# Pool asks for a group of four gathers only once the last group but one has landed

## The diff under test

Before group n, Pool also waits for the semaphore on which the gathers of group n - 2 count their landing: each of the four adds 16, so a buffer's semaphore is 64 higher with every group in it. The gathers, their order, their buffers and all other engines' programs are unchanged.

```diff
@@ -716,6 +716,7 @@
     LAST = NT * HALVES - 1
+    AHEAD = 2
 
     def run(step):
@@ -780,6 +781,8 @@
                 if n >= GROUPS:
                     wait(pool, "up_done", n + 1 - GROUPS)
+                if n >= AHEAD:
+                    pool.wait_ge(row_in[(n - AHEAD) % GROUPS], ((n - AHEAD) // GROUPS + 1) * 64)
                 if n == 6:
                     wait(pool, "amat_done", NM)
```

## The computation

```python
x = x + cross_attention(layernorm(x), ctx)         # x: 2 x 2048 x 512
x = x + ffn(layernorm(x))

def ffn(x):                                        # 8 heads, 128 x 128 = 16384 experts
    q = batchnorm(x @ w_q)
    sim = einsum('pbnhd,hkpd->pbnhk', q, keys)     # two sets of 128 scores a head
    sx, ix = top_k(sim[0], 8); sy, iy = top_k(sim[1], 8)
    scores, pk = top_k(sx[..., :, None] + sy[..., None, :], 8)   # of the 64 pairs
    indices = take_along_axis(ix * 128 + iy, pk)   # 8 heads x 8 = 64 experts a token
    wd, wu = down_embed[indices], up_embed[indices]
    h = gelu(einsum('bnd,bnhkd->bnhk', x, wd))
    return einsum('bnhk,bnhkd->bnd', softmax(scores) * h, wu)
```

## Where the time went without the edit

| | before |
|---|---|
| median of 3 runs | 3569.82 us (3569.14 to 3571.76) |
| profiled execution, its time | 3572.84 us |
| profiled execution, its span | 3571.0 us |
| TensorE busy | 2939.4 us (82%) |
| VectorE busy | 2390.2 us (67%) |
| ScalarE busy | 1818.0 us (51%) |
| Pool busy | 2139.4 us (60%) |
| gathers' queue (q0) | 294912 packets, 1073.87 MB, 79.0% of 16 engines' span |
| instruction queues (q8, q14) | 82 packets, 1.34 MB and 115 packets, 0.94 MB |

### One profiled run, no edit

One profiled execution on the slowest core, in us unless ns is written; L12 is line 12 of the kernel. 1 busy time (PEld: TensorE's weight loads), 2 busy tenths in 40 slices (PEclk: granted clock), 3 DMA queues, 4 the chain that ended last, 5 costly groups with the idle time before them and its releaser, 6 DMA issues.

```text
span 3571.0 us, 36102 instructions
## 1 busy us (share of the span) xinstructions
PE 2939.4 (82%) x10310; PEld 1428.9 (40%) x10310; DVE 2390.2 (67%) x5229; ACT 1818.0 (51%) x5592; POOL 2139.4 (60%) x2224
## 2 busy tenths in 40 slices
PE   8999996887788787878868887788887787787877
PEld 6777673333333333333323333333333333333333
DVE  6888354766666676767757766666676676676675
ACT  3555213555555455545545555555555454454555
POOL 2555304666666666666666666666666666666665
PEclk9999997998898899998889998999998989999988
DMA  6222006999999999999999999999999999999998
GB/s 219 74 69 67 16 25 251 358 362 368 371 362 364 368 359 366 363 378 365 358 361 365 364 366 363 363 359 363 366 363 369 371 359 366 368 358 364 365 358 318
DMA packets 324861, 1133.07 MB, mean 317 GB/s; under 512 B 36331, under 2 KB 36971, under 8 KB 324024
## 3 DMA queue, kind: packets, MB, share of 16 engines
q0 software_dynamic: 294912, 1073.87, 79.0%
q1 hardware_dynamic: 29088, 56.41, 4.4%
q10 hardware_dynamic: 664, 0.50, 0.1%
HBM read 1113.87 MB, written 16.78 MB: 317 GB/s over the span
## 4 chain that ended last, share of the span: by engine, by line
PE 30%; another core or an unknown queue 16%; ACT 14%; DVE 13%; issue 13%; DMA 0%; POOL 0%; POOLq 0%; DVEq 0%; ACTq 0%
PE banks L1369 23%; ACT rows L1180 9%; PE banks L1348 5%; DVE rows L972 4%; DVE expert_diag L986 3%; ACT expert_more_rows L1180 2%; DVE expert_top_s L887 1%; ACT expert_act_h L1192 1%; DVE expert_top_i L895 1%; PE banks L1283 1%; DVE expert_coef L978 1%; ACT L1192 1%; DVE expert_more_rows L972 0%; ACT banks L1171 0%
## 5 line engine op out<-in xcount | busy, mean ns | idle before, releaser
L788 POOL DMA_INDIRECT rows<-in_table,expert_idx x1824 | 1724.7, 946 | 993.4 <-issue 609.7
L1369 PE MATMUL banks<-rows,expert_diag 128*128 128x512 f32 x3640 | 1781.7, 640 | 526.3 <-issue 201.3
L1180 ACT ACTIVATE rows<-rows 128x512 f32<-128x512 f32 x1820 | 1121.3, 617 | 734.4 <-DVE expert_coef L978 415.8
L1369 PEld LDWEIGHTS banks<-rows,expert_diag 128*128 128x128 f32 x3640 | 733.7, 206 | 1524.2 <-issue 1130.6
L972 DVE TENSOR_TENSOR rows<-rows,banks 128x2048 f32<-128x2048 f32 x455 | 1036.1, 2277 | 13.0 <-issue 8.9
L978 DVE TENSOR_TENSOR expert_coef<-expert_act_h,expert_prob 128x4 f32<-128x4 f32 x511 | 81.5, 160 | 807.7 <-remote 372.2
L1348 PE MATMUL banks<-amat,expert_xnT 128*128 128x512 f32 x992 | 468.5, 595 | 11.3 <-ACT banks L1171 5.8
L986 DVE TENSOR_TENSOR expert_diag<-banks,expert_coef 128x512 f32<-128x512 f32 x511 | 347.4, 680 | 67.0 <-remote 47.7
L1180 ACT ACTIVATION_READ_ACCUMULATOR rows<-rows 128x1 f32 x1820 | 339.8, 187 | 0.8
L1348 PEld LDWEIGHTS banks<-amat,expert_xnT 128*128 128x128 f32 x992 | 188.3, 190 | 251.1 <-issue 240.3
L1192 ACT ACTIVATE expert_act_h<-expert_hid 128x4 f32<-128x4 f32 x511 | 105.0, 205 | 352.6 <-remote 266.8
(11 more groups left out here) (133 smaller groups left out, 2083.7 us busy)
## 6 DMA issues: line engine op xcount, KB each, us to landing
rows<-in_table,expert_idx POOLq DMA_INDIRECT x1824, 7.1
attention_xT_t<-in_x_T SPq DMA_DIRECT2D x32, 256.0 KB, 3.1
attention_x_t<-in_x SPq DMA_DIRECT2D x32, 256.0 KB, 3.0
x_dram<-rows SPq DMA_DIRECT2D x32, 256.0 KB, 2.0
expert_x_t<-x_dram SPq DMA_DIRECT2D x32, 256.0 KB
out_y<-expert_x_t SPq DMA_DIRECT2D x32, 256.0 KB
rows<-in_w_q SPq DMA_DIRECT2D x4, 1024.0 KB, 5.8
rows<-in_w_qT SPq DMA_DIRECT2D x4, 1024.0 KB, 8.5
```

Source lines behind the costliest of these rows:

```text
L788: gather = pool.indirect_dma_start(four(n)[:, k, :], None, table[:, :], bass.IndirectOffsetOnAxis(ap=idx[:, t % 2, at:at + 1], axis=0))
L1180: ins = act.activation(down, down, ACT.Copy, accum_out=hid[:, j % RING, k:k + 1])
L1369: mm = pe.matmul(out_ps[:, par, :], diag[:, j % RING, k, :], four(t * HALVES + j)[:, k, D:2 * D], start=(j == 0 and k == 0), stop=(j == HA ...
```

## A guess before measuring

The prediction took the gathers' DMA engines, busy for 0.96 of the stage, as the bound, leaving some 114 us idle. Winning half of it, 3,570 less 55, gave 3,515 us, range 3,450 to 3,590.

## Timing with the edit

The edit hardly moved the run time (-0.35%).

The changed kernel took 3557.34 us (median of 11 runs, 3550.75 to 3568.27) beside 3571.2 us of the kernel before; the ratio is 0.9965 with a 95% interval of 0.9954 to 0.9975. It is faster, by 0.35%: some 14 us between the medians, 10 us between the profiled spans (3571.0 and 3560.9 us; the profiled execution after, 3563.12 us, lies 6 us above the median). One of the 11 runs before took 4160.79 us, a slow execution that the ratio leaves out. The forecast was a gain of 55 us.

What follows compares the result with a forecast made beforehand.

Steps and rivals of the forecast that it cites:

- Pool's stops at a full ring: Pool, once all nine groups are taken: it stops (5.50 us in the stretch shown), the engines drain; the change makes this rarer.
- about five gathers: Gather queue: the median landing of 7.1 us was read as only about five gathers usually under way.
- the wait would bind only part of the time: Pool's new wait: the cap bites part of the time, so half of the 114 us was taken, 55 us.
- what a gain is won from: Gather stage, 640 to 3,500 us: DMA engines busy for 0.96, so any gain comes from the other 0.04.
- the missing 0.04, 114 us: Idle DMA share over the 2,860 us from 640 to 3,500 us, some 114 us, placed in Pool's stops.
- a queue of gathers that filled the ring of nine buffers: Pool asks every 1.25 us, gathers drain every 1.43 us, so the queue grows until all nine groups are taken.
- the long waits are waits for instructions: ScalarE's 19.40 us and VectorE's 1.31 us without a named release, read as waits for instructions queued beside the gathers.
- a shorter queue lets these through sooner: Instruction queues beside the gathers': a shorter gather queue lets instructions through sooner, shortens stalls and makes the full ring rarer.
- Pool was said to have the time for one more wait: Pool, per group: four gathers need 5.0 of 5.7 us, so the added wait fits.
- The other side: Late landing on one engine starves the others: 0.2 us in each of 512 groups, 100 us, 3,670 us; slower 0.22.

## Afterwards

### Why the prediction was half right: the direction held, the size failed at the limit

**What was right.** That the wait on landings would make Pool's stops at a full ring rarer, and the kernel somewhat faster. Stops over 2 us went from 105 (430 us) to 70 (216 us), and the time from 3571.2 to 3557.34 us, a ratio of 0.9965 (0.9954 to 0.9975). Also that the queue was short (the prediction said about five gathers; by rows moved it was 2.8 in the median) and that the wait would bind only part of the time: 5.2 gathers were under way at most before, 4.1 after, and a wait that allows one group more changed nothing (0.9999, 0.9986 to 1.0011).

**The step that failed: what a gain is won from.** The prediction took the DMA engines' share of 0.96 as the limit and the missing 0.04, 114 us, as the purse, and half of it, 55 us, as the gain; the gain was 14 us. But the gathers' bytes held nothing: with rows of half the size the rate fell from 365 to 185 GB/s and the DMA share to 0.65, and the time was 3573.03 us against 3573.83 us. The time in which at most four DMA engines were busy did fall, from 89 to 40 us. But the rows moved more slowly (172.4 against 171.1 ns, 22 us in all), and the last ask came only 16.4 us earlier. Nor was it a queue of gathers that filled the ring of nine buffers, as the prediction had it: with at most 5.2 gathers under way, hardly more than one group, the other buffers of a full ring held rows that had landed and that the engines weren't done with. The Trainium skill, "DMA: Bandwidth & Descriptors", section Specifications, gives about 358 GB/s as a core's share of the memory. The 365 GB/s of the kernel before lie 2% above it, as of a kernel at its limit; yet the run with half the bytes shows that it wasn't what set the time.

**The second step that failed: that the long waits are waits for instructions, and that a shorter queue lets these through sooner.** ScalarE's gaps over 7 us grew from 39 (438 us) to 45 (618 us), the longest from 19.9 to 28.1 us. With half rows 1.2 gathers were under way in the median instead of 2.8, and there were still 45 such gaps (486 us). So the length of the queue isn't what they hang on. Nor do they end on instructions. The 16 KB instruction packets are TensorE's: with one matmul in place of a group's four, 58 came in instead of 82. In the kernel before, from 640 to 3,450 us, only 2 of TensorE's 42 waits of over 5 us had such a packet inside them or within 1 us of them, and none of VectorE's 37 and ScalarE's 39 waits of over 7 us ended within 1 us after an 8 KB packet of the other instruction queue. The Trainium skill, "Runtime: NRT & Kernel Launch", section Instruction fetch mechanics, says that engines fetch their programs in 16 KiB blocks and that the cost is mostly hidden. TensorE's packets agree with the block, those of the other queue are of 8 KB, and the waits agree that the cost is hidden.

What the long waits end on, wherever the trace shows it, is a semaphore, and often one that comes up late. Of VectorE's 37 waits, 36 ended within 0.1 us of the raise of a semaphore that it waited for; in 30 of these the last instruction to raise it had ended more than 1.5 us before the raise, 16.9 us at most. One of them, from the timeline of the kernel before:

```profile
1039.69 1.88 PE L1348 MATMUL banks<-amat,expert_xnT 128*128 128x512 f32 x4
1041.40 3.60 PE L1369 MATMUL banks<-rows,expert_diag 128*128 128x512 f32 x8
...
1050.17 0.16 DVE L978 TENSOR_TENSOR expert_coef<-expert_act_h,expert_prob 128x4 f32<-128x4 f32 x1 [10.84 <-remote]
```

VectorE waited for the scores, the four matmuls that end at 1041.57 us. Their semaphore came up at 1050.15 us, and VectorE went on at 1050.17 us. The ends of matmuls are modelled, but ScalarE, whose ends are not, shows the same with itself: its gelu waits for its own sums, and started 0.03 us after them in the median, but over 1 us after them in 76 of 450 cases (301 us in all, 9.62 us at most). With half the gathers none of 434 took longer than 0.03 us. Nor did any of 465 with all gathers and little work on each group, although 117 of ScalarE's other waits were over 7 us there; so which raises come late depends on the work too.

**The main cause.** The long waits hang on how many gathers Pool asks for. With two gathers in place of four in nearly every group, and everything else on VectorE, ScalarE and TensorE unchanged, they vanished (no ScalarE gap over 5 us, TensorE busy for 996.57 of 1,000 us), and the kernel took 2810.26 us in one run, beside 3580.74 us. With all 2,048 asks neither less work (3497.27 us) nor less work with half the bytes (3495.81 us, one run) came near that. The change takes away no ask. Pool was said to have the time for one more wait; that is so, but the others' waits come with its asking, and while Pool asks it is still busy for 0.94 us of every 1.25 us. The change leaves the main cost where it was, and so it moved the time by 0.35% and not by 1.5%.

**Where the 0.35% comes from.** This is in part argued. Pool asks more evenly. On average 2.4 groups instead of 3.4 stand between their last ask and their products, so a long wait of the compute engines meets a ring with more room, and Pool's stops get shorter. A memset of 326 ns ahead of each group on Pool, with no wait on landings, won something too, 0.9974 (0.9961 to 0.9987), with 3.1 groups in between and stops of 355 us where before had 430. That the two win in the same way isn't shown. In the changed kernel's profiled run, what was won is 24 us of Pool's pauses; 8 us went into slower asks and 6 us into a longer end, and 10 us were left between the two profiled spans.

**The other side, weighed too heavily.** That engines would run dry between groups while Pool asks for the next (3,670 us) didn't come. With little work on each group, where the gathers have the best chance to be the limit, the wait still gained: 3485.92 against 3497.27 us.

**What stays open.** Why the raises come late isn't shown, and the trace has no record of many of them. Whether the asks as such or the number of rows that they queue make the waits isn't told apart either: halving the gathers halved both. Nor is it settled what Pool's stops do. Before, 24 of VectorE's 37 waits of over 7 us ended while Pool stood still for over 1 us, after the change 15 of 42; as Pool's stops shrank, ScalarE's long waits grew. A stop may let late raises through, or may only end on the same raises, as Pool waits for one of TensorE's.

### What to carry to other kernels

A DMA share of 0.96 isn't a limit until less traffic has been seen to save time: halve the bytes at the same number of transfers, and the number at the same bytes, and see which one moves. Where several engines stand still at once and nothing named ends it, look for what runs back to back beside them, here Pool's asks, and take some of those away; pacing them or shortening their queue won 0.3%, while leaving out half of them took over 20% off the time. Before a wait with no named cause is put down to instructions, look whether an instruction packet landed at its end, and when the semaphore that it waits for came up. A long wait and a stop of another engine that end together don't tell which one causes the other.

### What the runs showed of the hardware that was not expected

- Gathers of 128 rows asked for back to back on Pool (0.94 us busy of each 1.25 us) went with idle stretches of 10 to 28 us on the other engines; at 1,220 instead of 2,224 Pool instructions there were none on ScalarE over 5 us in the stage.
- Beside these gathers a semaphore came up as late as 16.9 us after the end of the last instruction to raise it (VectorE's waits in the kernel before), and ScalarE waited up to 9.62 us for its own.
- Half the bytes in the same number of gathers cost the DMA engines far more than half of their time: 0.65 of the stage against 0.96. A 4 KB packet, now two rows, took 227 ns in the mean instead of 171 ns.
- TensorE's granted clock, in the mean of the same millisecond, was 0.68 of full speed in the run with little work and half of the bytes (TensorE busy for 450.31 us), 0.90 before (803.69 us) and 1.00 with half the gathers (996.57 us). 1.00 is the upper of its two levels, 2.4 GHz, throughout; the others are means over both. The matmul of 512 columns with a group's diagonal took 594 ns in the mean with half the gathers and 640 ns before.
